# Quarters of w_v from ScalarE's DMA queue, attention scores in alternating row halves, and the last normalisation as ScalarE root and VectorE reciprocal

## Chip, cores and metric

One Trainium2 chip, all 8 of its cores. Each core works on 8 of the 64 graphs with its own copy of the program and talks to no other core. The metric is the device time in microseconds of the slowest core.

## The reference

Per graph there are 128 nodes of 512 numbers and a 128x128 adjacency matrix. In shortened form:

```python
h = relu(layernorm(x))                                    # 64 graphs, 128 x 512
edge = LN(attn(h @ Wq, h @ Wk, h @ Wv, adj.T) + h)        # n2e, 8 heads of 64
node = LN(h + attn(h @ Wq2, edge @ Wek, edge @ Wev, adj)) # e2n
f    = gelu(node @ W1 + b1) @ W2 + b2                     # 512 -> 2048 -> 512
out  = x + LN(node + f)                                   # LN: (x - m) / sqrt(v + 1e-5) * g + b
```

Every product has biases, every LN but the first a gain and a shift. Masked scores are set to minus infinity ahead of the softmax.

## The kernel before

The 8 graphs of a core are two groups (`GROUPS`) of four blocks (`GB`) of 128 rows. All engines walk through one list of steps (`program_steps`: `attention_steps(0)`, `attention_steps(1)`, `ffn_steps`), each engine issuing its own part of a step; semaphores join them. The order of the work is therefore the order of this list, written out by hand.

Large products run in a split form: each fp32 operand is stored as a high part of type fp32r and the rest, and TensorE (PE) makes three products of 512 columns for one (L1001 for the projections and the first half of the FFN, L1010 for its second half). The high part is a rounded copy made by ScalarE (ACT), VectorE (DVE) or GpSimd (POOL), the low part is a subtraction on DVE or POOL.

**The start.** SP's queue issues the four blocks of x (L504; blocks 0 and 1 into `x_row`, 2 and 3 into `h_row`), then the four quarters of w_v (L512, into the buffer `proj_q2`, which is a staging buffer as long as it isn't needed), w_q, the small columns and rows of biases, w_k, the masks. The buffers of w_v and w_q are used again, so SP issues w_q2 (second query weights, L514, also into `proj_q2`) only when the four low parts of w_v are made, and w_ek when those of w_q are. DVE takes the statistics of blocks 0 to 3 first (L796), then splits the quarters of w_v (L828, L822) and makes the low parts of the transposed h (`hT_lo`, L816). POOL makes the factors of each normalisation, ACT applies them and the relu (L672), PE transposes (L970), ACT copies the high part (L682). The first tile of PE is that of v for block 0; after it come four tiles of q and four of k, which need all four blocks of `hT`.

**Scores.** For each block of each attention layer (16 times in all) PE makes the scores of eight heads in two banks of four heads (L1045). A head has 64 channels, and these lie in partitions 0 to 63 for an even head (`par` 0) and 64 to 127 for an odd one (`par` 1). `SCORE_ORDER` sets the order of the pairs (j, par):

```python
SCORE_ORDER = ((0, 0), (1, 0), (0, 1), (2, 0), (1, 1), (3, 0), (2, 1), (3, 1))
```

The products are plain fp32, and the trace has two records, here called passes, for each of them. When j is 3 the bank is released to DVE, which adds the mask (L882), takes the maximum (L885) and subtracts it (L887).

**The end.** The last four FFN tiles are multiplied block by block (`late_down`, L1010), so that block b is done while PE works on b + 1. DVE adds the residual (L933), takes statistics and moments (L939, L946) and subtracts the mean times the gain (`centre`, L954). POOL makes 1/sqrt(v + eps) with an addition and a power (L658, L660). The last step (`out`) of blocks 0 and 1, the entries of `SHARED_OUTS`, is a scaling on ACT (L790) and an addition on POOL (L666); that of blocks 2 and 3 is one instruction on DVE (L962). SP stores each block (L578).

Of the kernel before, what the change touches and what calls it, by code (L numbers as in the profile page):

```python
# [26 lines left out]
ACT = mybir.ActivationFunctionType  # L27
# [3 lines left out]
P = 128  # L31
D = 512
KT = D // P
H = 8
HD = D // H
HU = H // 2
HV = HD + 1
GB = 4
GROUPS = 2
# [3 lines left out]
LN_EPS = 1e-5  # L43
# [20 lines left out]
SHARED_OUTS = tuple((GROUPS - 1, b) for b in range(GB - 2))  # L64
# [16 lines left out]
SCORE_ORDER = ((0, 0), (1, 0), (0, 1), (2, 0), (1, 1), (3, 0), (2, 1), (3, 1))  # L81
# [178 lines left out]
def ffn_steps():  # L260
# [41 lines left out]
    for b in range(GB):  # L302
        out.extend([("late_down", b), ("add_res", 1, b), ("stats", 1, b), ("moments", 1, b)])
        if b:
            out.append(("out", 1, b - 1))
        out.append(("centre", 1, b))
    out.append(("out", 1, GB - 1))
# [25 lines left out]
def build(nc, x, adj_by_layer, w, cols, bias_rows, n2, w1, w2, ffn_cols, ffn_rows, out):  # L333
# [10 lines left out]
    with ctx:  # L344
        def sb(name, shape, dt=F32, scope=ctx, align=32):
            return scope.enter_context(nc.sbuf_tensor(name, shape, dt, align_bytes=align))

        def sem(name):
            return ctx.enter_context(nc.semaphore(name))
# [11 lines left out]
        neg_half = sb("neg_half", [P, 1])  # L361
# [76 lines left out]
        s_bias_ev = sem("s_bias_ev")  # L438
# [61 lines left out]
        def _(sp):  # L500
# [4 lines left out]
            for i, kind in enumerate(W_ORDER):  # L505
                if i >= 3:
                    for k in range(KT):
                        wait_lo(sp, i - 3, k)
                pieces = w[kind].rearrange("(k p) n -> p k n", p=P)
                if i == 0:  # L510
                    for k in range(KT):
                        sp.dma_start(stage_of[kind][:, k, :], pieces[:, k, :]).then_inc(s_first[k], 16)  # L512
                else:
                    sp.dma_start(stage_of[kind], pieces).then_inc(s_stage[i % 3], 16)  # L514
                if i == 1:
                    sp.dma_start(col[:, :, :], cols).then_inc(s_const, 16)
                    sp.dma_start(bias_row["v"][:, :], bias_rows[0].partition_broadcast(P)).then_inc(s_const, 16)
                elif i == 2:
                    sp.dma_start(bias_row["ev"][:, :], bias_rows[1].partition_broadcast(P)).then_inc(s_bias_ev, 16)
                    for layer in range(2):  # L520
                        sp.dma_start(mask[layer][:, :, :], adj_v[layer][0]).then_inc(s_adj[layer], 16)
# [61 lines left out]
        def _(pool):  # L583
            nc.gpsimd.memset(ident[:, :], 0.0).then_inc(s_ident0, 1)
            nc.gpsimd.memset(neg_half[:, :], -0.5).then_inc(s_ident0, 1)
            pool.wait_ge(s_ident0, 2)
# [30 lines left out]
            for step in steps:  # L617
# [31 lines left out]
                elif step[0] == "moments":  # L649
# [4 lines left out]
                    if (g, b - 2) in SHARED_OUTS:  # L654
                        pool.wait_ge(s_scaled, b - 1)
                    else:
                        wait_alone(pool, s_out, n - 1)
# [11 lines left out]
        def _(act):  # L669
# [50 lines left out]

            for b in range(GB):
                relu_x(b, b, x_row if b < 2 else h_row)
                if b:
                    turn_hi("h", 0, b - 1)
# [11 lines left out]
            for step in steps:  # L736
# [48 lines left out]

                elif step[0] == "out" and step[1:] in SHARED_OUTS:
                    g, b = step[1:]
                    act.wait_ge(s_centred, g * GB + b + 1)
                    act.wait_ge(s_rstd_out, g * GB + b + 1)
                    nc.scalar.activation(n_row[g][b], n_row[g][b], ACT.Copy,  # L790
                                         scale=rstd_out[:, b % 2:b % 2 + 1]).then_inc(s_scaled, 1)

        @block.vector
        def _(dve):
# [76 lines left out]
            for step in steps:  # L871
# [75 lines left out]
                elif step[0] == "centre":  # L947
# [4 lines left out]
                    if n == 0:  # L952
                        dve.wait_ge(s_rows, 16 * 5)
                    nc.vector.scalar_tensor_tensor(n_row[g][b], n_row[g][b], mv_out[:, b % 2, 0:1], gain3,  # L954
                                                   ALU.subtract, ALU.mult).then_inc(s_centred, 1)
                elif step[0] == "out" and step[1:] not in SHARED_OUTS:
# [210 lines left out]
```

## Time and profile before

| what | value |
|---|---|
| median of 3 runs | 409.53 us (408.69 to 411.59) |
| the profiled execution's own time | 408.96 us |
| its span on the slowest core (core 2) | 407.0 us |
| spans of the eight cores | 405.2 to 407.0 us |
| PE busy | 391.9 us (96%) |
| DVE busy | 246.1 us (60%) |
| ACT busy | 172.4 us (42%) |
| POOL busy | 104.8 us (26%) |
| bytes moved | 30.55 MB, mean 75 GB/s |

The span reaches from the first to the last instruction of one core; the time of the execution is 1.96 us longer than that of the slowest core. PE is the bound by its share; ACT, DVE and POOL matter where PE waits for them or after PE's last product. The DMA engines are busy in the first 40 us and little after that.

### The profile page before, as it was taken

The page shows a single profiled execution, that of the slowest core. Times are in us where ns is not written, and L with a number is a line of the kernel's source. Part 1 is how long each engine was busy: PE and PEld are TensorE (multiplying, and loading weights), DVE is VectorE, ACT ScalarE, POOL GpSimd, SP SyncE. Part 2 cuts the span into 40 slices and gives each one's busy share as a digit, 9 for nine tenths or more (in the row PEclk, how much of TensorE's full clock was granted, in tenths as well). Part 3 has the DMA queues.
Part 4 walks back from the last instruction along what each step waited for, and adds up shares of the span by engine and source line. Part 5 has one row for each costly group of instructions (what it writes and reads, how often), then busy time and mean ns, then how long its engine had stood idle before and what let it go on. Part 6 is the DMA issues. An engine that isn't in the chain of part 4 may idle for free.

```text
span 407.0 us, 5866 instructions; the slowest of 8 cores (405.2 to 407.0 us)
## 1 busy us (share of the span) xinstructions
PE 391.9 (96%) x2132; PEld 328.1 (81%) x2132; DVE 246.1 (60%) x429; ACT 172.4 (42%) x306; POOL 104.8 (26%) x157
## 2 busy tenths in 40 slices
PE   7898999999999999999999999999999999999992
PEld 7686888878888888887888887788888888888881
DVE  3726888561566579965467875754972856313165
ACT  3447456635244557766735676432421011111110
POOL 4400033221023223231001233004940119800025
PEclk9999999999999999999999999999999999999997
DMA  8996000130003134261112412326100014000002
GB/s 205 237 256 233 2 27 28 27 103 0 2 26 101 56 105 104 82 185 48 53 52 77 130 54 77 119 64 186 48 1 0 27 52 129 2 0 2 0 0 104
DMA packets 18316, 30.55 MB, mean 75 GB/s; under 512 B 2032, under 2 KB 4080, under 8 KB 18288
## 3 DMA queue, kind: packets, MB, share of 16 engines
q1 hardware_dynamic: 18288, 30.18, 25.5%
q8 instruction: 17, 0.28, 0.3%
q14 instruction: 11, 0.09, 0.1%
HBM read 27.03 MB, written 3.15 MB: 74 GB/s over the span
## 4 chain that ended last, share of the span: by engine, by line
PE 79%; DMA 7%; DVE 6%; ACT 3%; POOL 2%; issue 1%; SPq 0%; POOLq 0%; DVEq 0%
PE bank L1001 45%; PE bank L1010 19%; PE bank L1067 6%; DMA proj_q<-in_w_q 4%; PE bank L1045 4%; PE bank L1054 4%; PE bank L970 2%; DMA h_row<-in_x 2%; ACT row L756 1%; DMA x_row<-in_ffn_w 1%; DVE w_v_lo L822 1%; POOL row L666 1%; ACT w_q_hi L701 1%; DVE peak L885 1%; DVE prob L887 1%
## 5 line engine op out<-in xcount | busy, mean ns | idle before, releaser
L632 POOL TENSOR_TENSOR row<-row,h_row 128x256 f32<-128x256 f32 x32 | 24.0, 749 | 129.2 <-DVE row L901 129.2
L783 ACT ACTIVATE proj_k<-bank,bias_up 128x512 f32<-128x512 f32 x24 | 16.6, 690 | 79.7 <-PE bank L1001 79.7
L1001 PE MATMUL bank<-hT_hi,w_q_hi 128*128 128x512 f32 x96 | 39.6, 413 | 0.7 <-DVE w_q_lo L822 0.4
L926 DVE CAST act_hi<-proj_k 128x512 fp32r<-128x512 f32 x24 | 15.0, 627 | 38.2 <-PE bank L1010 37.8
L1001 PE MATMUL bank<-hT_hi,w_q_lo 128*128 128x512 f32 x96 | 37.7, 393 | 0.0
L1001 PE MATMUL bank<-hT_lo,w_q_hi 128*128 128x512 f32 x96 | 37.4, 390 | 0.0
L750 ACT ACTIVATE prob<-prob 128x512 f32<-128x512 f32 x32 | 20.1, 629 | 32.3 <-DVE prob L887 32.3
L739 ACT ACTIVATE probT<-bank 128x512 f32<-128x512 f32 x32 | 19.1, 596 | 26.4 <-PE bank L1054 26.3
L882 DVE TENSOR_TENSOR prob<-bank,mask 128x512 f32<-128x512 f32 x32 | 21.9, 684 | 3.3 <-PE bank L1045 3.1
L658 POOL TENSOR_SCALAR var_out<-mv_out 128x1 f32<-128x1 f32 x8 | 5.1, 638 | 72.2 <-DVE mv_out L946 72.2
L887 DVE TENSOR_TENSOR prob<-prob,peak 128x512 f32<-128x512 f32 x32 | 22.4, 700 | 1.1
L928 DVE TENSOR_TENSOR act_lo<-proj_k,act_hi 128x512 fp32r<-128x512 f32 x24 | 22.4, 935 | 0.8
L885 DVE TENSOR_REDUCE peak<-prob 128x4 f32<-128x512 f32 x32 | 22.0, 686 | 1.1
L1001 PEld LDWEIGHTS bank<-hT_hi,w_q_hi 128*128 128x128 f32 x96 | 18.1, 188 | 5.2 <-POOL w_q_lo L606 1.2
L1001 PEld LDWEIGHTS bank<-hT_hi,w_q_lo 128*128 128x128 f32 x96 | 18.0, 188 | 4.1
L895 DVE RECIPROCAL recip<-bank 128x4 f32<-128x4 f32 x32 | 5.6, 174 | 25.7 <-PE bank L1067 25.6
L1001 PE MATMUL bank<-hT_hi,w_k_hi 128*128 128x512 f32 x48 | 19.5, 406 | 1.3 <-ACT proj_k L715 1.3
L1054 PE MATMUL bank<-ident,prob 128*128 128x128 f32 x128 | 20.2, 280 | 0.4 <-ACT prob L750 0.3
L1001 PEld LDWEIGHTS bank<-hT_lo,w_q_hi 128*128 128x128 f32 x96 | 18.1, 189 | 3.1
L1001 PE MATMUL bank<-hT_hi,w_k_lo 128*128 128x512 f32 x48 | 18.9, 393 | 0.0
L1001 PE MATMUL bank<-hT_lo,w_k_hi 128*128 128x512 f32 x48 | 18.7, 390 | 0.0
L1067 PEld LDWEIGHTS bank<-val_ev,probT 128*128 128x128 f32 x128 | 16.8, 191 | 1.3
(192 smaller groups left out, 1050.7 us busy)
## 6 DMA issues: line engine op xcount, KB each, us to landing
x_row<-in_ffn_w SPq DMA_DIRECT2D x32, 256.0 KB, 2.7
h_row<-in_x SPq DMA_DIRECT2D x18, 256.0 KB, 2.6
val_v<-in_x SPq DMA_DIRECT2D x8, 256.0 KB, 4.1
x_row<-in_x SPq DMA_DIRECT2D x6, 256.0 KB, 4.3
proj_q<-in_w_v SPq DMA_DIRECT2D x4, 256.0 KB, 7.0
proj_ek<-in_w_q SPq DMA_DIRECT2D x1, 1024.0 KB, 10.6
val_ev<-in_w_k SPq DMA_DIRECT2D x1, 1024.0 KB, 15.3
proj_q<-in_w_q SPq DMA_DIRECT2D x1, 1024.0 KB, 17.3
```

The lines of the kernel that those rows point to most:

```text
L632: nc.gpsimd.tensor_tensor(dst, dst, parity_heads(h_row[b % 2][:, :], par), ALU.add).then_inc(s_add, 1)
L739: nc.scalar.activation(probT[:, :], ps_probT[:, :], ACT.Copy).then_inc(s_pt_evac, 1)
L750: nc.scalar.activation(prob[unit % 2][:, :], prob[unit % 2][:, :], ACT.Exp, scale=SCALE).then_inc(s_exp, 1)
L783: nc.scalar.activation(act_f(f), ps_tile[n % 2][:, :], ACT.Gelu, bias=bias_up[:, t:t + 1]).then_inc(s_gelu, 1)
L882: nc.vector.tensor_tensor(dst, src, mask[layer][:, v // 2, :].unsqueeze(1).broadcast_to([P, HU, P]), ALU.add).then_inc(s_masked, 1)
L885: nc.vector.tensor_reduce(peak[:, unit % 2, :], dst, AX.X, ALU.max).then_inc(s_peak, 1)
L887: nc.vector.tensor_tensor(dst, dst, peak[:, unit % 2, :].unsqueeze(2).broadcast_to([P, HU, P]), ALU.subtract).then_inc(s_shift, 1)
L928: nc.vector.tensor_tensor(lo, act_f(f), hi.bitcast(F32), ALU.subtract).then_inc(s_act, 1)
L1001: last = nc.tensor.matmul(ps_tile[n % 2][:, :], lhsT, rhs, start=(k == 0 and i == 0), stop=(k == KT - 1 and i == 2))
L1010: mm = nc.tensor.matmul(ps_down[b][:, :], a[:, b * P:(b + 1) * P], c[t], start=(start and i == 0), stop=(stop and i == 2))
L1054: last = nc.tensor.transpose(ps_probT[:, j * P:(j + 1) * P], prob[unit % 2][:, j * P:(j + 1) * P], ident[:, :])
L1067: last = nc.tensor.matmul(ps_av[par][:, j * HV:(j + 1) * HV], probT[:, j * P:(j + 1) * P], (val_ev if layer else val_v)[:, b, 2 * j + par, ...
```

## The change

Three edits.

1. ACT issues the four quarters of w_v, ahead of all its other work, once POOL has cleared `ident` and `neg_half`. SP no longer issues them. ACT's first automatic table load now stands behind these issues.
2. `SCORE_ORDER` becomes (0,0), (0,1), (1,0), (1,1), ... : the two row halves in strict turns.
3. In the last normalisation of group 1, ACT takes the square root of v + eps and DVE its reciprocal, in place of POOL's addition and power. Block 2 joins `SHARED_OUTS`, and each block's reciprocal stands right behind its `centre` on DVE. Group 0 keeps POOL's form.

```diff
-SHARED_OUTS = tuple((GROUPS - 1, b) for b in range(GB - 2))
+SHARED_OUTS = tuple((GROUPS - 1, b) for b in range(GB - 1))
-SCORE_ORDER = ((0, 0), (1, 0), (0, 1), (2, 0), (1, 1), (3, 0), (2, 1), (3, 1))
+SCORE_ORDER = tuple((j, par) for j in range(HU) for par in range(2))
@@ ffn_steps
-        out.extend([("late_down", b), ("add_res", 1, b), ("stats", 1, b), ("moments", 1, b)])
-        if b:
-            out.append(("out", 1, b - 1))
-        out.append(("centre", 1, b))
-    out.append(("out", 1, GB - 1))
+        out.extend([("late_down", b), ("add_res", 1, b), ("stats", 1, b), ("moments", 1, b), ("centre", 1, b),
+                    ("invert", 1, b), ("out", 1, b)])
@@ SP
-                if i == 0:
-                    for k in range(KT):
-                        sp.dma_start(stage_of[kind][:, k, :], pieces[:, k, :]).then_inc(s_first[k], 16)
-                else:
+                if i > 0:
                     sp.dma_start(stage_of[kind], pieces).then_inc(s_stage[i % 3], 16)
@@ POOL
+            nc.gpsimd.memset(eps[:, :], LN_EPS).then_inc(s_ident0, 1)
+            pool.wait_ge(s_ident0, 3)
...
-                elif step[0] == "moments":
+                elif step[0] == "moments" and step[1] == 0:
@@ ACT
+            act.wait_ge(s_ident0, 2)
+            first_pieces = w["v"].rearrange("(k p) n -> p k n", p=P)
+            for k in range(KT):
+                nc.scalar.dma_start(stage_of["v"][:, k, :], first_pieces[:, k, :]).then_inc(s_first[k], 16)
...
+                elif step[0] == "moments" and step[1] == 1:
+                    n = GB + step[2]
+                    act.wait_ge(s_mv_out, n + 1)
+                    if step[2] == 0:
+                        act.wait_ge(s_ident, 1)
+                    act.wait_ge(s_rstd_out, n - 1)
+                    nc.scalar.activation(std_out[:, n % 2:n % 2 + 1], mv_out[:, n % 2, 1:2], ACT.Sqrt,
+                                         bias=eps[:, :]).then_inc(s_std_out, 1)
@@ DVE
+                elif step[0] == "invert":
+                    g, b = step[1:]
+                    dve.wait_ge(s_std_out, b + 1)
+                    if b >= 2:
+                        dve.wait_ge(s_scaled, b - 1)
+                    nc.vector.reciprocal(rstd_out[:, b % 2:b % 2 + 1], std_out[:, b % 2:b % 2 + 1]).then_inc(s_rstd_out, 1)
```

How the instructions stand. Names are those of buffers; line numbers of the changed kernel differ from those of the kernel before. ACT's first rows before:

```order
L672 ACT_TABLE_LOAD
L672 ACTIVATE x_row0<-x_row0,ln_next 128x512 [waits s_ln_x]
L672 ACTIVATE x_row1<-x_row1,ln_next 128x512 [waits s_ln_x]
L682 ACTIVATE hT_hi<-bank7 128x4x128 [waits s_turn_h0]
L672 ACTIVATE h_row0<-h_row0,ln_next 128x512 [waits s_ln_x]
```

and with the change:

```order
L716 DMA proj_q2<-in_w_v 128x512 [waits s_ident0]
L716 DMA proj_q2<-in_w_v 128x512 x3
L664 ACT_TABLE_LOAD
L664 ACTIVATE x_row0<-x_row0,ln_next 128x512 [waits s_ln_x]
L664 ACTIVATE x_row1<-x_row1,ln_next 128x512 [waits s_ln_x]
L674 ACTIVATE hT_hi<-bank7 128x4x128 [waits s_turn_h0]
```

Four DMA issues have come ahead of the table load and of the first relu; on SP the same four are gone between x and w_q.

PE's scores of the second block of a layer before (bank0 is the even half, bank1 the odd one):

```order
L1045 MATMUL bank0<-proj_k,proj_q 128x128 [waits s_masked]
L1045 MATMUL bank0<-proj_k,proj_q 128x128
L1045 MATMUL bank1<-proj_k,proj_q 128x128 [waits s_masked]
L1045 MATMUL bank0<-proj_k,proj_q 128x128
L1045 MATMUL bank1<-proj_k,proj_q 128x128
L1045 MATMUL bank0<-proj_k,proj_q 128x128
L1045 MATMUL bank1<-proj_k,proj_q 128x128 x2
```

and with the change:

```order
L1057 MATMUL bank0<-proj_k,proj_q 128x128 [waits s_masked]
L1057 MATMUL bank1<-proj_k,proj_q 128x128 [waits s_masked]
L1057 MATMUL bank0<-proj_k,proj_q 128x128
L1057 MATMUL bank1<-proj_k,proj_q 128x128
L1057 MATMUL bank0<-proj_k,proj_q 128x128
L1057 MATMUL bank1<-proj_k,proj_q 128x128
L1057 MATMUL bank0<-proj_k,proj_q 128x128
L1057 MATMUL bank1<-proj_k,proj_q 128x128
```

Before, two even products open the group and two odd ones close it; now the banks take turns throughout.

DVE's last rows before (blocks 2 and 3 of group 1):

```order
L954 SCALAR_TENSOR_TENSOR row2<-row2,mv_out,x_row1 128x512 [waits s_mv_out]
L933 TENSOR_TENSOR row3<-bank5,row3 128x512 [waits s_res,s_down]
L939 BN_STATS st_out<-row3 128x6 [waits s_mv_out,s_sum_out]
L946 BN_AGGR mv_out<-st_out 128x2 [waits s_bn_out,s_rstd_out,s_centred]
L962 SCALAR_TENSOR_TENSOR row2<-row2,rstd_out,val_v 128x512 [waits s_xb,s_rstd_out,s_centred]
L954 SCALAR_TENSOR_TENSOR row3<-row3,mv_out,x_row1 128x512 [waits s_mv_out]
L962 SCALAR_TENSOR_TENSOR row3<-row3,rstd_out,val_v 128x512 [waits s_xb,s_rstd_out,s_centred]
```

and with the change:

```order
L959 SCALAR_TENSOR_TENSOR row2<-row2,mv_out,x_row1 128x512 [waits s_mv_out]
L967 RECIPROCAL rstd_out<-std_out 128x1 [waits s_scaled,s_std_out]
L938 TENSOR_TENSOR row3<-bank5,row3 128x512 [waits s_res,s_down]
L944 BN_STATS st_out<-row3 128x6 [waits s_mv_out,s_sum_out]
L951 BN_AGGR mv_out<-st_out 128x2 [waits s_bn_out,s_rstd_out,s_centred]
L959 SCALAR_TENSOR_TENSOR row3<-row3,mv_out,x_row1 128x512 [waits s_mv_out]
L967 RECIPROCAL rstd_out<-std_out 128x1 [waits s_scaled,s_std_out]
L974 SCALAR_TENSOR_TENSOR row3<-row3,rstd_out,val_v 128x512 [waits s_xb,s_rstd_out,s_centred]
```

A reciprocal stands behind each `centre`, and the wide last step of block 2 is gone from between the rows of block 3. On ACT a table load, a root for each block and the scaling of row2 are new:

```order
L779 ACTIVATE proj_k<-bank3,bias_up 128x512 [waits s_act,s_tile]
L789 ACT_TABLE_LOAD [waits s_rstd_out,s_ident]
L789 ACTIVATE std_out<-mv_out,eps 128x1 [waits s_mv_out]
L795 ACTIVATE row0<-row0,rstd_out 128x512 [waits s_rstd_out,s_centred]
L789 ACTIVATE std_out<-mv_out,eps 128x1 [waits s_rstd_out,s_mv_out]
```

The table load stands behind the last gelu and ahead of the wait for the moments.

## Rows read from the trace of the kernel before

**Rows 1.** Spans of the cores, us from first to last instruction, mean granted clock.

```profile
core 2: 407.0 us, clock 0.993
...
core 6: 406.3 us, clock 0.994
```

**Rows 2.** The chain that ended last, shares of the span by engine.

```profile
PE 79%; DMA 7%; DVE 6%; ACT 3%; POOL 2%; issue 1%; SPq 0%; POOLq 0%; DVEq 0%
```

**Rows 3.** The chain that ended last, in order of time: start us, us, what.

```profile
2.10 6.44 DMA h_row<-in_x
...
15.22 17.31 DMA proj_q<-in_w_q
```

**Rows 4.** Timeline of DVE, first 17 us: start us, us, what [idle before <-releaser].

```profile
8.57 0.69 DVE L796 BATCH_NORM_STATS2 st_x<-h_row 128x6 f32<-128x512 f32 x1 [0.51 <-DMA h_row<-in_x]
...
9.46 0.39 DVE L828 CAST w_v_hi<-proj_q 128x512 fp32r<-128x512 f32 x1
...
15.72 1.29 DVE L822 TENSOR_TENSOR w_q_lo<-proj_ek,w_q_hi 128x512 fp32r<-128x512 f32 x2
```

**Rows 5.** Timeline of PE: first tile of q, and a k tile.

```profile
16.56 0.47 PE L1001 MATMUL bank<-hT_hi,w_q_hi 128*128 128x512 f32 x1 [0.41 <-DVE w_q_lo L822]
...
19.47 0.50 PE L1001 MATMUL bank<-hT_hi,w_q_hi 128*128 128x512 f32 x1 [0.28 <-POOL w_q_lo L606]
...
35.37 0.50 PE L1001 MATMUL bank<-hT_hi,w_k_hi 128*128 128x512 f32 x1 [1.28 <-ACT proj_k L715]
```

**Rows 6.** SP's issues: start us, us, queue, line, destination<-source, count.

```profile
2.58 1.86 SPq L512 DMA_DIRECT2D proj_q<-in_w_v  x4
```

**Rows 7.** Groups by line: busy us, mean ns of one, idle before and its releaser.

```profile
L672 ACT ACT_TABLE_LOAD x1 | 1.3, 1283 | 0.7 <-PEq L1157 0.7
...
L719 ACT ACTIVATE ln_cur<-ln_next 128x8 f32<-128x8 f32 x2 | 0.4, 200 | 0.0
...
L895 DVE RECIPROCAL recip<-bank 128x4 f32<-128x4 f32 x32 | 5.6, 174 | 25.7 <-PE bank L1067 25.6
```

**Rows 8.** Timeline of ACT, the first relu.

```profile
5.90 0.81 ACT L672 ACTIVATE x_row<-x_row,ln_next 128x512 f32<-128x512 f32 x1 [3.90 <-POOL ln_next L597]
```

**Rows 9.** DMA issued 3.99 us in (w_v's last quarter): size, us to landing.

```profile
proj_q<-in_w_v SPq DMA_DIRECT2D x1, 256.0 KB, 7.2
```

**Rows 10.** Windows, core 2: us, busy of PE, PEld, DVE, ACT, POOL, PEclk, DMA share, GB/s.

```profile
8.00:10.00 2.00, 1.71 (x15) 1.49 (x14) 1.36 (x5) 1.03 (x3) 1.29 (x4) 1.00 1.03 330
```

**Rows 11.** Timeline of DVE, last blocks.

```profile
393.60 0.69 DVE L933 TENSOR_TENSOR row<-bank,row 128x512 f32<-128x512 f32 x1
...
395.44 0.75 DVE L954 SCALAR_TENSOR_TENSOR row<-row,mv_out,x_row 128x512 f32<-128x512 f32 x1
...
399.04 0.69 DVE L933 TENSOR_TENSOR row<-bank,row 128x512 f32<-128x512 f32 x1
...
401.46 0.75 DVE L954 SCALAR_TENSOR_TENSOR row<-row,mv_out,x_row 128x512 f32<-128x512 f32 x1
402.72 0.75 DVE L962 SCALAR_TENSOR_TENSOR row<-row,rstd_out,val_v 128x512 f32<-128x512 f32 x1 [0.52 <-DVE row L954]
```

**Rows 12.** Timeline of PE, one group of scores, then its last passes in narrow windows.

```profile
56.22 1.26 PE L1045 MATMUL bank<-proj_k,proj_q 64*128 64x128 f32 x16
...
57.10 0.38 PE L1045 MATMUL bank<-proj_k,proj_q 64*128 64x128 f32 x3
...
57.21 0.27 PE L1045 MATMUL bank<-proj_k,proj_q 64*128 64x128 f32 x1
...
57.41 0.33 PE L1054 MATMUL bank<-ident,prob 128*128 128x128 f32 x1
```

**Rows 13.** Timeline of POOL: block 1's last step, and the last reciprocal root.

```profile
399.61 1.26 POOL L666 TENSOR_TENSOR row<-row,val_v 128x512 f32<-128x512 f32 x1
...
401.70 0.92 POOL L660 TENSOR_TENSOR rstd_out<-var_out,neg_half 128x1 f32<-128x1 f32 x1
```

**Rows 14.** Timeline of ACT, the last gelu.

```profile
387.93 0.69 ACT L783 ACTIVATE proj_k<-bank,bias_up 128x512 f32<-128x512 f32 x1 [2.03 <-PE bank L1001]
```

More of the change, by code:

```diff
@@ L360, in build @@
         val_v = sb("val_v", [P, GB, H, HV])
-        neg_half = sb("neg_half", [P, 1])
+        neg_half, eps, std_out = sb("neg_half", [P, 1]), sb("eps", [P, 1]), sb("std_out", [P, 2])
         col, ffn_col, bias_up = sb("col", [P, 6, KT]), sb("ffn_col", [P, 2, KT]), sb("bias_up", [P, FT])
@@ L437, in build @@
         s_const, s_ident0, s_ident, s_ones = sem("s_const"), sem("s_ident0"), sem("s_ident"), sem("s_ones")
-        s_bias_ev = sem("s_bias_ev")
+        s_bias_ev, s_std_out = sem("s_bias_ev"), sem("s_std_out")
         s_first = [sem(f"s_first{k}") for k in range(KT)]
@@ L585, in _ @@
             nc.gpsimd.memset(neg_half[:, :], -0.5).then_inc(s_ident0, 1)
-            pool.wait_ge(s_ident0, 2)
+            nc.gpsimd.memset(eps[:, :], LN_EPS).then_inc(s_ident0, 1)
+            pool.wait_ge(s_ident0, 3)
             nc.gpsimd.affine_select(out=ident[:, :], in_=ident[:, :], compare_op=ALU.not_equal, fill=1.0,
@@ L653, in _ @@
                     wait(pool, s_rstd_out, n)
[L654 to L657, printed above, removed]
+                    wait_alone(pool, s_out, n - 1)
                     nc.gpsimd.tensor_scalar(var_out[:, :], mv_out[:, b % 2, 1:2], LN_EPS, None, ALU.add).then_inc(s_var_out, 1)
```

## The prediction

> **What bounds the kernel now.** I read the spans of the cores first. The slowest core needs 407.0 us, the next one 406.3 [rows 1], so anything that only helps the slowest core is worth 0.7 us at most. The chain that ended last is 79% PE [rows 2]: from some 20 us to 399 us nearly all time is PE's own, and an edit pays where it shortens PE's row, moves its start, or shortens the tail behind its last product. The change touches these three places and nothing between. So I read the start (SP's issues, landings, DVE, PE), one of the 16 groups of scores, and the last 14 us.
>
> At the start the reader is to see a relay. The last block of x is issued 2.10 us in and lands at 8.54 [rows 3]; DVE starts its statistics at 8.57, goes on to w_v at 9.46 without a wait, works with hardly a gap, and reaches the first low part of w_q at 15.72 [rows 4]; PE starts the q tiles at 16.56, held by that [rows 5]. From the landing of the last block to the q tiles are 8.0 us.
>
> **Edit 1, w_v from ACT's queue.** Removed: four issues on SP, 1.86 us in all [rows 6], so w_q is issued at 2.6 in place of 4.5 us, and all behind it earlier. Added: four issues on ACT. Priced by SP's 0.47 each, they run from about 1.0 to 2.9 us, and the table load of 1.28 behind them [rows 7] ends near 4.2. ACT's first relu starts at 5.90 today, behind POOL's factors [rows 8], and its block can't land sooner than now, so the issues and the load stay hidden by 1.7 us. If that cover went, the first blocks would be late, but not the last one, which decides.
>
> What is moved past x is the point. Today x is whole at 8.54, and the last quarter of w_v, issued at 3.99, lands 7.2 later, at 11.2 [rows 3, 9]. Meanwhile the DMA engines are full (share 1.03, 330 GB/s [rows 10]): no spare bandwidth fetches w_v beside x. With two queues the same 2 MB come, and only the order is open; the trace has no case of two queues. Bounds for the last block of x: not before 8.54 if ACT's packets stood behind x, 11.2 if they come in equal turns from the start. Because nothing in the rows gives x a preference, I take near-equal turns with x a little ahead, since its first block is issued before ACT's first quarter: 10.9, or 2.4 us later. DVE's order puts all four statistics ahead of w_v, so it can't use quarters that land sooner; its relay moves whole, and the q tiles start at 16.56 + 2.4 = 19.0.
>
> The Trainium skill ("DMA: Bandwidth & Descriptors", section "Issuing engines are not separate DMA queues") says that DMAs started by different engines run on the same 16 DMA engines and interleave, and that issuing on several saves only the sequencer's time. By that rule the 1.86 us of issue are all that is gained and x pays for w_v; with it the sum is the one above, without it (x first) that of rival B. No row here shows two queues at once.
>
> Some of the 2.4 comes back. PE's products follow each other 0.227 us apart where nothing waits (12 for each block at the end, two blocks in 399.04 - 393.60 = 5.44 [rows 11]). In the first q tile nine of them, from 16.56 to 19.47 [rows 5], take 2.91 in place of 2.04, mostly for low parts that POOL makes. With w_q landing as before and PE 2.4 us later these parts are ready; of the 0.87 I leave 0.2 for the products that start slowly after a wait: -0.65. Net on an ordinary core **+1.8 us**. On core 2 PE also waits 1.28 us at 35.37 for ACT [rows 5], which was held by w_q2 landing at 15.22 + 17.31 = 32.53 [rows 3]. If that landing stays (17.31 us for 1 MB, where w_v's last quarter behind 1.75 MB took 7.2: it is bound by what is queued ahead, not by its issue), a later PE absorbs the wait: net +0.5 on core 2. Ends kept for the range: 0 less 0.3 (x unmoved, w_q a little sooner) and +3.0.
>
> **Edit 2, scores.** A group has 16 passes. Its rows show pairs: at the end two passes start together at 57.10, and one alone at 57.21; the next instruction starts at 57.41, 0.20 after it [rows 12]. Two halves thus run side by side, a pass each per 0.11 us, and the odd half, which got a late share of the order, has one pass left over. Strict turns put it into the free place: the last pair starts near 57.12, 0.09 sooner. 16 groups of 0.09 are -1.5; the first group of a layer waits for tiles, and two groups lie beside waits of PE for DVE, so I count 14: **-1.3 us**. Ends: 0 (PE makes up the place elsewhere) and -1.7 (0.11 x 16). Added wait: the second product now waits for the odd bank where the third did; DVE has read that bank before the group starts, since no wait stands in the row. If it had not, the even half would be held 0.1 us. Above nothing: the even bank is released by its eighth pass, as before, so DVE isn't later.
>
> **Edit 3, the end.** Block 3 today: residual 399.04, centre 401.46 (behind block 2's wide step), POOL's factor ends 401.70 + 0.92 = 402.62, last step 402.72 to 403.47 [rows 11, 13]. After: from residual to the end of centre DVE needs 2.59 (393.60 to 395.44 + 0.75 [rows 11]). A reciprocal of 128x4 takes 0.17 [rows 7], with its gap 0.20, so a block costs DVE 2.79 where PE delivers one every 2.72: three reciprocals put block 3's residual at 399.26. Centre ends at 401.85, the root (as ACT's 128x8 copy, 0.20 [rows 7]) is done beside it, the reciprocal ends 402.05, and the last step, with 0.1 for its wait, ends 402.9: **-0.55 us**. Block 2's way starts with its reciprocal near 399.2 and has a scaling on ACT (no wider than the relu's 0.81 [rows 8]) and an addition on POOL (1.26 [rows 13]): it ends near 401.3, ahead of block 3. The table load finds ACT idle between 388.62 [rows 14] and the first root near 392.8: 4.2 us for 1.28, free. Was it behind the wait for the moments, the first block would be 1.3 us late and blocks 2 and 3 with it, since DVE's reciprocal waits; the order shows it ahead. Ends: -1.0 (reciprocals hidden) and +0.3 (a 128x1 root and reciprocal of 0.4 each with their waits).
>
> **Sum.** Core 2: 407.0 + 0.5 - 1.3 - 0.55 = 405.65. Core 6: 406.3 + 1.8 - 1.85 = 406.25, now the slowest. With the 1.96 us around the span that is 408.2, against 408.96 of the profiled execution: -0.75. The runs' median is 0.57 above that execution; -0.75 from there is 408.8. I put the forecast between the two, at **408.5**.
>
> **Rivals.** *B: x is served first.* The last block lands at 8.54 as today and w_v behind it. Then the start gives -0.3, the wait of core 2 stays, and the time is 408.96 - 0.3 - 1.3 - 0.55 = 406.8. For it: x is issued first. Against: w_v's first quarter, near 1.0, is issued before x's last block at 2.10.
>
> *C, slower: the delay runs through w_q2.* SP issues w_q2 only when the low parts of w_v are made, at 15.22 today [rows 3]; with DVE 2.4 later that is 17.6. If the transfers ahead are done by then, w_q2 lands 2.4 later, ACT's split and PE's restart at 35.37 move with it, nothing is absorbed, and an unlucky core pays the whole of it. With x landing at the late end (+3.0): 408.96 + 3.0 - 1.3 - 0.55 = 410.1. It decides once the queue runs dry before 17.6 us; for it, w_q is issued 1.9 sooner, against it, 17.31 us for 1 MB tell of a long queue.
>
> *D: the turns give nothing.* If switching halves costs what the free place gives, edit 2 is 0 and the time 408.5 + 1.3 = 409.8. Against it: the middle of the group, where halves already alternate, keeps 0.11 a pair. By the Trainium skill ("TensorEngine Tiling (Array Packing)", "Key Properties") different tiles run loads and products in parallel; the pairs of this trace agree (two passes at 57.10).
>
> **How the numbers follow.** Forecast 0.42, B 0.26, C 0.18, D 0.14. About 1% (4.1 us) is what a measurement of this kernel tells from no change; no case alone reaches it. Faster by more needs B, a full tail and core 2's wait gone (406.8 - 1.3 - 0.45 = 405.0): 0.05. Slower by more needs C with a lower clock of PE in its longer pauses (PEclk is 1.00 today [rows 10]; at the half level 12 products of 0.23 would cost 2.7 more): 0.04. Range 406.4 to 410.6: below B by 0.4 for the size of the tail, above C by 0.5 for the spread of runs.
>
> **What would show it.** In the changed profile: DVE's fourth statistics near 10.9 and PE's q tiles near 19.0, with no waits for POOL's w_q_lo; 0.90 us between the first and the last pass of a group (now 0.99), with a pair at its end; a table load of ACT right behind the last gelu; DVE's last step ending 3.65 us after block 3's residual starts (now 4.43). Wrong if the fourth statistics stay near 8.6 (B), if PE waits longer than 1.3 us in a k tile (C), or if the groups keep a lone last pass (D).

## The result, and the profile after

The changed kernel takes 410.33 us (median of 20 runs, 409.79 to 410.9) against 409.38 for the kernel before (20 runs beside it): a ratio of 1.0021 with a 95% interval of 1.0012 to 1.0029. The profiled execution took 409.79 us, before 408.96. The forecast was 408.5. The time went up by 0.8 to 0.95 us where it should have gone down by 0.75.

In this document a stage is read on all eight cores and the median is given, since landings at the start shift single cores by a microsecond either way. The stages are the time to the start of the first score product, the time from there to the last score product, from that to the start of PE's last product, and the tail from there to the end of the span.

| stage, median of 8 cores, us | before | after | difference |
|---|---|---|---|
| start to first score | 39.46 | 41.49 | +2.0 |
| first to last score | 191.94 | 190.19 | -1.75 |
| last score to PE's last product | 165.71 | 169.37 | **+3.65** |
| tail | 8.32 | 6.56 | -1.75 |

The three stages that the change touches come out near the forecast or better. The fourth, in which no instruction of PE was changed, moved, added or removed, costs more than all of it. The medians of single stages don't add up exactly; the median span went from 405.85 to 407.58.

**The spans** of the cores (to be read against [rows 1]): before, core 2 was 0.7 above the next one; now it isn't the slowest.

```profile
core 2: 407.7 us, clock 0.998
core 3: 407.9 us, clock 0.996
core 4: 408.0 us, clock 0.996
...
core 6: 406.5 us, clock 0.996
```

**The start**, timelines of SP's and ACT's issues, of DVE, of POOL and of PE on core 4 (against [rows 4 to 6, 8]). Columns: start, duration, engine, line, operation, destination<-source, idle time before and its releaser.

```profile
2.57 0.47 SPq L508 DMA_DIRECT2D proj_ek<-in_w_q  x1
...
1.00 1.85 ACTq L716 DMA_DIRECT2D proj_q<-in_w_v  x4
2.88 1.28 ACT L664 ACT_TABLE_LOAD   x1 [2.88 <-issue]
6.47 0.81 ACT L664 ACTIVATE x_row<-x_row,ln_next 128x512 f32<-128x512 f32 x1 [2.32 <-POOL ln_next L592]
...
10.91 0.69 DVE L801 BATCH_NORM_STATS2 st_x<-h_row 128x6 f32<-128x512 f32 x1 [1.09 <-DMA h_row<-in_x]
...
18.00 2.37 DVE L827 TENSOR_TENSOR w_q_lo<-proj_ek,w_q_hi 128x512 fp32r<-128x512 f32 x2
...
18.05 3.46 POOL L601 TENSOR_TENSOR w_q_lo<-proj_ek,w_q_hi 128x512 fp32r<-128x512 f32 x2 [3.38 <-ACT w_q_hi L693]
...
18.82 0.47 PE L1013 MATMUL bank<-hT_hi,w_q_hi 128*128 128x512 f32 x1 [0.33 <-DVE w_q_lo L827]
...
20.42 0.50 PE L1013 MATMUL bank<-hT_hi,w_q_hi 128*128 128x512 f32 x1 [0.66 <-DVE w_q_lo L827]
```

The four issues take 1.85 us and the table load ends at 4.16, 2.3 ahead of the first relu: hidden, as priced. The fourth statistics start at 10.91 (forecast 10.9) and PE's q tiles at 18.82 (forecast 19.0). What is new stands in the rows at 18.0: DVE's two subtractions for w_q_lo take 2.37 in place of 1.29 [rows 4], because POOL's two run at the same time, and PE now waits for DVE in the first q tile.

**A group of scores**, timeline of PE on core 4 (against [rows 12]). The group takes 1.16 in place of 1.26, and the row after it starts 1.09 after the group's start, before 1.19. From the start of the first pass to that of the last are 0.89 us, before 0.99, in 15 of the 16 groups; the first group of all has 1.07, before 1.29.

```profile
56.72 1.16 PE L1057 MATMUL bank<-proj_k,proj_q 64*128 64x128 f32 x16
57.81 0.66 PE L1066 MATMUL bank<-ident,prob 128*128 128x128 f32 x4
```

**The FFN.** Here are groups of PE by line and shape, core 4, 320 to 390 us, of the kernel before and then of the one after: count, busy us, mean ns of one.

```profile
L1001 PE MATMUL bank<-nT_b_hi,w_k_hi 128*128 128x512 f32 x16 | 6.2, 389 | 0.0
...
L1010 PE MATMUL bank<-eT_hi,act_hi 128*128 128x512 f32 x16 | 6.2, 389 | 0.0
```

```profile
L1013 PE MATMUL bank<-nT_b_hi,w_k_hi 128*128 128x512 f32 x16 | 6.3, 394 | 0.0
...
L1022 PE MATMUL bank<-eT_hi,act_hi 128*128 128x512 f32 x16 | 6.3, 394 | 0.0
```

Names, shapes and counts are the same, nothing waits (0.0), and each product is 5 ns longer. The starts tell it better than the modelled ends: 233 ns from the start of one product to that of the next, before 227. On core 4, 528 products are of this kind; at 6.2 ns they are 3.3 us. Some 130 more, 12 at a time, stand right behind such ones and take 230 ns in the mean (the first nine are late, then they come at 227 again): 0.4 us. Together that is 3.7 of the 3.9 us that core 4 loses in this stage. It isn't the clock, which is granted in full. The row is a window of core 4 after: us, busy time of PE, PEld, DVE, ACT and POOL, granted clock, DMA share, GB/s.

```profile
310.00:320.00 10.00, 10.00 (x45) 8.14 (x44) 5.42 (x9) 0.80 (x2) 0.00 (x0) 1.00 0.00 0
```

**The end**, timelines of ACT and DVE and the store's issue, core 4 (against [rows 11, 13, 14]).

```profile
390.43 0.69 ACT L779 ACTIVATE proj_k<-bank,bias_up 128x512 f32<-128x512 f32 x1 [2.11 <-PE bank L1013]
391.13 1.28 ACT L789 ACT_TABLE_LOAD   x1
...
403.59 0.29 ACT L789 ACTIVATE std_out<-mv_out,eps 128x1 f32<-128x1 f32 x1 [1.12 <-DVE mv_out L951]
...
401.50 0.15 DVE L967 RECIPROCAL rstd_out<-std_out 128x1 f32<-128x1 f32 x1
401.75 0.69 DVE L938 TENSOR_TENSOR row<-bank,row 128x512 f32<-128x512 f32 x1
...
403.59 0.77 DVE L959 SCALAR_TENSOR_TENSOR row<-row,mv_out,x_row 128x512 f32<-128x512 f32 x1
404.28 0.15 DVE L967 RECIPROCAL rstd_out<-std_out 128x1 f32<-128x1 f32 x1
404.52 0.75 DVE L974 SCALAR_TENSOR_TENSOR row<-row,rstd_out,val_v 128x512 f32<-128x512 f32 x1
```

The table load is free, the root (0.29) is done beside centre, and from block 3's residual to the end of DVE are 3.52 us (4.43 before, 3.65 forecast). But the tail got shorter by 1.7, not 0.55. Half of that is in the last store, whose issue is read with its time to landing; q14 is the queue that the trace calls instruction. Of the kernel before, 402.2 to 404.8 us on core 4:

```profile
q14 instruction: 1, 0.01, 0.7%
issues: line engine op xcount, KB each, median us to landing
out<-row SPq DMA_DIRECT2D x1, 256.0 KB, 3.0
```

Of the kernel after, 405.2 to 407.5 us, there is no transfer of the instruction queue, and the store takes 2.2:

```profile
q1 hardware_dynamic: 205, 0.35, 41.9%
issues: line engine op xcount, KB each, median us to landing
out<-row SPq DMA_DIRECT2D x1, 256.0 KB, 2.2
```

### The profile page after: what moved, and what is told of

Read it like the earlier page. It is cut to its first block and busy times, and to the rows that moved or that the text cites. A ratio compares the mean times of both kernels' runs of the same rounds, so it can differ in the third digit from the quotient of the medians.

```text
span 408.0 us, 5868 instructions; the slowest of 8 cores (406.4 to 408.0 us)
## 1 busy us (share of the span) xinstructions
PE 393.0 (96%) x2132; PEld 326.3 (80%) x2132; DVE 247.9 (61%) x432; ACT 175.5 (43%) x312; POOL 102.2 (25%) x151
## 5 line engine op out<-in xcount | busy, mean ns | idle before, releaser
L931 DVE CAST act_hi<-proj_k 128x512 fp32r<-128x512 f32 x24 | 16.8, 701 | 35.5 <-PE bank L1022 34.9
L735 ACT ACTIVATE probT<-bank 128x512 f32<-128x512 f32 x32 | 19.1, 597 | 24.9 <-PE bank L1066 24.8
L1079 PEld LDWEIGHTS bank<-val_v,probT 128*128 128x128 f32 x128 | 16.7, 191 | 1.3
```

What stands on the lines that cost most here:

```text
L735: nc.scalar.activation(probT[:, :], ps_probT[:, :], ACT.Copy).then_inc(s_pt_evac, 1)
L931: nc.vector.tensor_copy(hi, act_f(f)).then_inc(s_act_hi, 1)
L1079: last = nc.tensor.matmul(ps_av[par][:, j * HV:(j + 1) * HV], probT[:, j * P:(j + 1) * P], (val_ev if layer else val_v)[:, b, 2 * j + par, ...
```

## Where the FFN's 3.65 us come from

**Theory A: addresses.** Edit 3 adds two small buffers, `eps` and `std_out`, 32 bytes of a partition each, in the middle of the kernel's buffers. All that is allocated behind them moves by 64 bytes, the large ones by 128. Offsets in a partition, modulo 256 bytes, before and after, as the order, sizes and alignments of the buffers in the two kernels give them:

```
                                          before   after
w_*_hi, w_*_lo, hT_hi, hT_lo, eT_hi, eT_lo   128     128
act_hi, act_lo, w2_end_hi, w2_end_lo         128       0
nT_b_hi, nT_b_lo                             128       0
```

Of the FFN's products 528 multiply one of the first row with one of the others (act with w_ek, w_ev and eT, whose buffers hold FFN weights by then; nT_b with w_q, w_k and w_v; w2_end with hT). In the changed kernel, where both operands moved, or neither, and no product of the first kind stands right before (core 4, 300.9 to 306.2 us: twelve of hT with w_q, twelve of w2_end with act), they are 227.5 ns apart. **Rivals:** another timing of the engines beside PE, or an effect of the three edits themselves.

**e2_pad64**: the kernel before and nothing else than 64 unused bytes.

```diff
+        sb("unused", [P, 16])        # behind neg_half
```

> The kernel before with 64 bytes of unused buffer behind neg_half and nothing else: the large buffers behind it move by 128 bytes, as in the changed kernel. Theory P: the FFN's products are 0.233 us apart in place of 0.227, the time rises by 2.5 to 3.2 us, ratio 1.006 to 1.008. Rival T: ratio 1.000.

Measured: 413.01 us, ratio 1.005 [1.0024, 1.0076], a little under the 1.006 to 1.008 that was expected; last score to last product 169.50 (before 165.71), 233 ns from product to product on all cores. None of the three edits is in it, so they are out as a cause. This run, e1_packed, e4_edits23 and e8_all128 were measured beside each other, and the kernel before took 410.88 us there, against 409.33 to 409.81 on the other occasions: their ratios are lower by 0.3 to 0.4% than the times would give against 409.38.

**e1_packed**: all three edits, with the new values in the 32 bytes of `neg_half`, so that no other buffer moves.

```diff
-        neg_half, eps, std_out = sb("neg_half", [P, 1]), sb("eps", [P, 1]), sb("std_out", [P, 2])
+        small = sb("small", [P, 4])
+        neg_half, eps, std_out = small[:, 0:1], small[:, 1:2], small[:, 2:4]
```

> The changed kernel, with eps and std_out put into the 32 bytes that neg_half already holds, so that every other buffer stands at its address of before. Theory P (placement: the two new small buffers pushed act_hi, act_lo, w2_end and nT_b by 128 bytes, and a product whose two operands differ modulo 256 bytes takes 233 ns in place of 227): PE's products in the FFN are 0.227 us apart again, the span from the first L1010-type product to the last shrinks by some 3.2 us, and the time falls by 2.5 to 3.2 us from the changed kernel's, to about 0.994 to 0.996 of before. Rival T (a late effect of the changed order or of the table load, not of addresses): nothing changes, ratio 1.002.

Measured: 407.39 us (406.9 to 407.79), ratio 0.9919 [0.9889, 0.995]; FFN stage 165.57, 227 ns. Against the changed kernel's 410.33 that is 2.9 us, less than the 3.8 of this stage; in the medians of the cores the scores' stage goes the other way, as told under "What each edit is worth". The same group as above is back at its old mean:

```profile
L1014 PE MATMUL bank<-nT_b_hi,w_k_hi 128*128 128x512 f32 x16 | 6.2, 389 | 0.0
```

**e8_all128**: is it the address itself or the difference? 128 unused bytes ahead of all buffers move everything alike.

```diff
+        sb("unused", [P, 32])        # ahead of the first buffer
```

> The kernel before with 128 unused bytes ahead of all buffers, so that all of them move by 128 and no two differ. If what counts is the difference between the two operands of a product: ratio 1.000 and 0.227 us. If what counts is each address by itself (a multiple of 256 is slow): the FFN and the projections are both slow, 0.233, and the ratio is 1.01 or more.

Measured: 410.05 us, ratio 0.9986 [0.9967, 1.0006], FFN stage 166.10, 227 ns. All operands now stand at 0 modulo 256 and nothing is slow: it isn't the address by itself, and what is left is the difference between the two operands of a product.

**e9_ntb128** and **e13_ntb256** move nT_b alone of the products' operands, by 128 and by 256 bytes.

```diff
+        sb("unused", [P, 32])        # e9: ahead of nT_b; e13: [P, 64]
```

> The kernel before with 128 unused bytes ahead of nT_b alone. If the difference between the operands of one product is what counts: the 192 products of the first FFN half of group 1 (nT_b against w_q, w_k, w_v) are 0.233 us apart, those of the second half and of group 0 stay at 0.227; some 1.2 us more, ratio 1.003. If every product near a misplaced buffer is slow: 3 us.

> The kernel before with 64 unused fp32 numbers per partition (256 bytes) ahead of nT_b alone; with 128 bytes there the products that load nT_b came 233 ns apart in place of 227, and the time rose by 0.25%. Theory A, what counts is the difference of the operands' addresses modulo 256 bytes: products of nT_b stay at 227 ns, and the time is that of the kernel before within 0.1%. Rival, any shift of nT_b against the other operand costs: 233 ns again and +0.25%. Either way the w_end products keep 227 ns.

Measured: with 128 bytes 411.11 us, ratio 1.0025 [1.0007, 1.0044]; the products that load nT_b are 233 ns apart, the others, of which some stand right behind them, 228; the stage takes 167.23. DVE's cast into act_hi, which is longer in the changed kernel, is as short here as before (621 ns for 627), so its timing isn't the cause either. With 256 bytes 409.38 us, ratio 0.9996 [0.9981, 1.0011], 227 ns for both. By line and shape, 320 to 390 us, core 4, e9_ntb128 first, then e13_ntb256:

```profile
L1002 PE MATMUL bank<-nT_b_hi,w_k_hi 128*128 128x512 f32 x16 | 6.3, 394 | 0.0
...
L1011 PE MATMUL bank<-eT_hi,act_hi 128*128 128x512 f32 x16 | 6.2, 390 | 0.0
```

```profile
L1002 PE MATMUL bank<-nT_b_hi,w_k_hi 128*128 128x512 f32 x16 | 6.2, 389 | 0.0
```

Theory A holds, and the rivals fall: a product of 512 fp32r columns here takes 6 ns (2.7%) more when its operands' offsets differ by 128 bytes modulo 256, and nothing more when they differ by 0. Why that is so no run shows, and other differences than 128 were not tried on the large operands.

## What each edit is worth

**e7_queue**, **e5_scores** and **e6_end** are the kernel before with one edit each (the end with its values packed, so that nothing moves); **e4_edits23** is e1_packed with w_v issued by SP again.

```diff
 # e4_edits23, against e1_packed
-            for k in range(KT):
-                nc.scalar.dma_start(stage_of["v"][:, k, :], first_pieces[:, k, :]).then_inc(s_first[k], 16)
+                if i == 0:
+                    for k in range(KT):
+                        sp.dma_start(stage_of[kind][:, k, :], pieces[:, k, :]).then_inc(s_first[k], 16)
```

> The kernel before with the first edit alone (w_v from ACT's queue). If the start's delay is passed on whole: first scores 2.0 us later on the middle core, ratio 1.004 to 1.005; if the slowest core absorbs its wait for w_q2, as predicted, the median rises by less, 1.001 to 1.004.

> The kernel before with the second edit alone (scores in strict turns). From the changed trace a group is 0.10 us shorter 16 times, and the first group of each projection waits 0.22 less: 1.3 (as predicted) to 1.8 us less, ratio 0.9955 to 0.997. If PE's time came back in later waits: 1.000.

> The kernel before with the third edit alone, addresses as before. By the changed trace 1.7 us less from PE's last product to the end of the span (6.6 in place of 8.35), ratio 0.996. By the predicted term (0.55 us): 0.9985. The trace is to show whether the store of block 3 lands sooner after its issue.

> The changed kernel without its first edit (w_v issued by SP again, ahead of w_q) and with the addresses of before. By the traces the start costs 2.0 us, the scores give 1.6 and the end 1.7. Theory P with these: 0.991 to 0.993 of before (3.0 to 3.6 us less), and 1.5 to 2 us less than the packed kernel. If the start's delay is absorbed elsewhere, it equals the packed kernel (0.995).

The last four columns are the stages of the first table, in us.

| kernel | us | ratio to before | first score | scores | FFN | tail |
|---|---|---|---|---|---|---|
| e7_queue (edit 1) | 410.42 | 1.0005 [0.9987, 1.0022] | 41.65 | 191.83 | 165.90 | 8.32 |
| e5_scores (edit 2) | 408.33 | 0.995 [0.993, 0.997] | 40.06 | 190.57 | 165.96 | 8.32 |
| e6_end (edit 3, packed) | 407.48 | 0.9937 [0.9915, 0.9959] | 39.84 | 191.92 | 166.01 | 6.75 |
| e4_edits23 (2 and 3, packed) | 405.94 | 0.9893 [0.9862, 0.9923] | 39.83 | 190.86 | 165.40 | 6.74 |

Edit 2 alone takes 1.4 us out of the scores' stage (forecast 1.3) and nothing elsewhere. PE's time in the score products falls from 19.2 to 17.5 us in every kernel with this edit, 1.7 us, more than was forecast, since all 16 groups are shorter. How much of it the stage shows differs: 1.06 in e1_packed and e4_edits23, 1.75 in the changed kernel. In e1_packed PE needs 0.7 us more than in the changed kernel around the products of probT and val_ev (12.3 against 11.6); e2_pad64, without edit 2, also has a stage 0.4 shorter than the kernel before. So the moved buffers seem to give a part back in this stage; no run was made to show it.

Edit 3 takes 1.6 out of the tail. Edit 1 moves the first score 2.2 us later and no later stage gives any of it back. Its whole cost, with the others in place, is e1_packed against e4_edits23, measured beside each other: 407.39 - 405.94 = 1.45 us. Its own ratio to the kernel before can't be told from 1; there the trace speaks, not the time.

## Why edit 1 gives nothing back

The forecast let 0.65 us come back, since the low parts that POOL makes would be ready. They aren't: POOL's w_q_lo waits for ACT's w_q_hi (3.38 us of waiting in the row above), and ACT comes to w_q_hi only when it has done with the last block of x. On core 1 of the changed kernel w_q has landed at 14.20, and ACT starts the split at 15.22, right behind its work on x. DVE and POOL then start their pieces together. From PE's first q product to the first score are 22.91 us, in the median of the cores, and 22.86 before: nothing came back.

**e11_q_dve**: edit 1 alone, all four pieces of w_q_lo on DVE.

```diff
-LO_BY = {"pool": [(1, 2), (1, 3)]}
+LO_BY = {"pool": []}
```

> Edit 1 alone, with the two pieces of w_q_lo that POOL makes given to DVE: DVE makes all four. With edit 1 alone DVE and POOL work side by side on w_q_lo, DVE's two take 3.3 us and POOL's two 3.0 us, where in the kernel before two took 1.3 and 2.6. Theory A, they slow each other: alone DVE needs 0.65 us for each, four in 2.6 us, from 18.3 to 20.9, and PE's waits in the q tile for w_q_lo are at most the 1.0 us of edit 1 alone; the first score comes as early as with edit 1 alone or up to 0.5 us sooner. Rival, a subtraction of this form is slow there for another reason (its operand is still being loaded, say): four take 4 us or more, and the first score comes 1 us or more later than with edit 1 alone. The whole time is within 0.2% of edit 1 alone in either case; the trace decides.

Timeline of DVE, core 4:

```profile
17.77 1.28 DVE L823 TENSOR_TENSOR w_q_lo<-proj_ek,w_q_hi 128x512 fp32r<-128x512 f32 x2
18.96 0.69 DVE L840 TENSOR_TENSOR val_v<-bank,bias_v 128x512 f32<-128x512 f32 x1
19.57 1.29 DVE L823 TENSOR_TENSOR w_q_lo<-proj_ek,w_q_hi 128x512 fp32r<-128x512 f32 x2
```

Two pieces take 1.28 us on every core, where with POOL beside it seven of eight cores of e7_queue have 2.37 or more. PE's waits for w_q_lo fall from 1.0 to 0.3 us, and from the first q product to the first score are 22.33 us in place of 22.91. Theory A holds: 0.58 us came back, where it had said up to 0.5. The first score comes at 40.91 in place of 41.65; the rest of that difference is x, which landed a little sooner in this execution. The time is 409.26 us, ratio 1.0001 [0.9988, 1.0013], not to be told from edit 1 alone. By the rule of the Trainium skill ("SBUF — State Buffer", section "Who interferes with whom"), a VectorE instruction with two inputs in SBUF contends with a GpSimd instruction that reads SBUF; the 1.28 and 2.37 us of these rows agree with it.

**e14_both** takes the same step in e4_edits23, where w_v comes from SP.

> Edits 2 and 3 with the two new buffers inside neg_half's, w_v issued by SP as before, and all four pieces of w_q_lo made by DVE. In the kernel before, POOL's two pieces take 2.6 us and end near 19.3 us, DVE's first two end at 16.9 and PE waits 1.1 us for POOL's. Theory A: DVE makes the other two behind val_v, from 17.4 to 18.7 us, so that PE waits about 0.6 us less in the q tile: the first score comes 0.3 to 0.6 us sooner than with edits 2 and 3 alone and the time is up to 0.5 us less (ratio to the kernel before about 0.988). Rival: the q tile is then held by something else (the next weight's pieces, or the landing of w_k), and the time is that of edits 2 and 3 alone, ratio 0.989.

Measured: 405.76 us (405.62 to 406.71), ratio 0.9913 [0.9895, 0.9932]; from the first q product to the first score 22.35 us against 22.85 in e4_edits23, slowest core of the profiled execution 403.5 against 404.0. The start moved as theory A says. Whether the time did can't be told: the two kernels ran on different occasions, and their times differ by 0.18 us.

## Why the tail lost 1.7 us and not 0.55

Counted from the start of PE's last product on core 4, DVE ends after 4.85 us before and after 3.96 with the change: 0.89 sooner. That it is more than 0.55 has a plain reason: the forecast let three reciprocals push block 3's residual back by 0.22, and in the trace the residual starts as soon as PE's bank is there, 0.43 after PE's last product began, before 0.42. That isn't owed to the slower products: in e6_end, where they have their old 227 ns, it starts at 0.45. There DVE's steps overlap a little:

```profile
398.24 0.15 DVE L967 RECIPROCAL rstd_out<-small 128x1 f32<-128x1 f32 x1
398.32 0.67 DVE L938 TENSOR_TENSOR row<-bank,row 128x512 f32<-128x512 f32 x1
...
400.13 0.96 DVE L959 SCALAR_TENSOR_TENSOR row<-row,mv_out,x_row 128x512 f32<-128x512 f32 x1
```

The sum of durations, 2.79 a block, was too long as a price. In the packed kernel the last centre takes 0.96 us where it has 0.77 in the changed one, and DVE ends 0.7 sooner than before, not 0.9; why, was not looked for.

The other 0.8 us are the last store: on core 4 it lands 2.96 us after its issue before, and 2.17 after. In the kernel before, on all eight cores, 141 of its 144 packets have landed by some 6.6 us after PE's last product began and the last at 7.2; at 6.5 one transfer of 8192 bytes of the instruction queue (q14) starts. On core 4 that transfer runs from 6.54 to 6.85, and the three late packets start at 6.85, 6.95 and 7.20, the first of them as it ends. In the changed kernel that transfer starts at 3.3 to 3.8, and the last packets of the last store land with the others. The store that is under way then is block 2's, issued at 2.6, and it is the one that is slow, with 2.6 to 3.0 us on the eight cores against 2.0 to 2.2 before. On core 4 (issues of 403 to 404.6 us):

```profile
out<-row SPq DMA_DIRECT2D x1, 256.0 KB, 3.0
```

**e10b_fetch** was to move that transfer, by seven more instructions in POOL's program.

```diff
-            nc.gpsimd.memset(ident[:, :], 0.0).then_inc(s_ident0, 1)
+            for i in range(8):
+                nc.gpsimd.memset(ident[:, 16 * i:16 * i + 16], 0.0).then_inc(s_ident0, 1)
```

> The kernel before with POOL's first memset (of ident) in eight pieces of 16 columns, so that every later instruction of POOL stands seven places further on. In the kernel before, a transfer of 8192 bytes of the instruction queue (q14) starts 6.5 us after PE's last product on every core; of the last store's 144 packets 138 have landed by then and the other six land 0.6 us later. In every kernel with the new end that transfer comes 3.1 us earlier, beside block 2's store. Theory A, the transfer is POOL's own code and it holds up what stands behind it on one DMA engine: it now comes earlier by 1 us or more, the last store lands 0.6 us sooner, and from PE's last product to the end of the span are 7.7 us in place of 8.3; the time is 0.6 us less (-0.15%). Rival, the transfer belongs to another engine or to the end of the program: it stays at 6.5 us and the tail at 8.3. Third, it moves but the six packets stay late: then they are late for another reason.

Measured: 410.35 us, ratio 1.0012 [0.9993, 1.0031], tail 8.35. The rival held. Two earlier transfers of that queue moved (on core 4 one from 64.6 to 61.1 us, one from 240.8 to 232.7), so these are probably POOL's; the last one still starts 6.5 us after PE's last product, and the store still takes 3.0. From 402.0 to 404.6 us, core 4:

```profile
q14 instruction: 1, 0.01, 0.7%
issues: line engine op xcount, KB each, median us to landing
out<-row SPq DMA_DIRECT2D x1, 256.0 KB, 3.0
```

But e11_q_dve, which has two more instructions on DVE and two fewer on POOL, moved it: it starts 5.1 to 5.5 us after the start of PE's last product, the last store takes 2.0 to 2.2, and the tail is 7.8 to 8.0 though DVE ends 0.37 later than before. Edit 1, which this kernel also has, doesn't move it: 6.5 in e7_queue. Since seven more on POOL had left it in place, the likely cause is DVE's number of instructions, and edit 3, which adds four reciprocals to DVE and takes one wide step off, would move it in the same way. That is argued, as edit 3 changes the programs of ACT and POOL too, and no run changes DVE's number alone.

The Trainium skill ("Runtime: NRT & Kernel Launch", section "Instruction fetch mechanics") says that a sequencer fetches its next instructions with a DMA of its own and that this is mostly hidden. The rows agree that such transfers go on through the whole program (on core 4 of the kernel before from 41.8 to 403.9 us); that this one wasn't hidden is what the 0.8 us suggest. That the transfer holds up three packets of the store is inferred, since the trace doesn't tell which DMA engine a packet took. For it speaks that the first of them starts as the transfer ends; that in each kernel in which it starts during the last store that store takes 2.9 to 3.1, in each in which it doesn't 2.0 to 2.2; and that in the changed kernel block 2's store is long in its place.

## Why the prediction was wrong

**The step that failed** is in its first paragraph: "The change touches these three places and nothing between." It counted instructions and waits and had no term for the addresses that two new buffers move. That term is +3.65 us in the stage, 528 products by 6.2 ns and what stands behind them, and 2.9 us in the whole time (410.33 against 407.39), and it alone turns the sign. With it taken out (e1_packed) the profiled execution takes 407.29, 1.67 below the 408.96 of before; the forecast for that execution was 0.75 below. The range, 406.4 to 410.6, holds both; the chance of 0.91 for no change beyond 1% went to the right case. No rival had this mechanism. That the time of rival C (410.1) is near the measured one says nothing for C.

**Edit 1.** The bandwidth was shared as the sum had it: the block of x at 10.9, the q tiles at 18.82 for 19.0 on core 4, so rival B is out. In the median of the cores the q tiles start 2.0 later, for 2.4. A later first score by 2.0 to 2.2 us was measured for +1.8. The term that failed is the -0.65 that should come back: it was argued that "with w_q landing as before and PE 2.4 us later these parts are ready", which left out that ACT stands between w_q and POOL, and is late with x. For core 2 it was +0.5, and its first score went from 41.04 to 41.53, with its wait of 1.28 us gone. The number came out, the way to it only in part. The forecast let w_q2's landing stay at 32.53. It was issued 2.1 later (17.36) and landed 6.2 sooner, at 26.29; over the cores it lands at 26.3 to 32.5 before and at 24.8 to 28.1 after. In e7_queue, with the same edit, core 2 has its first score at 42.47, so the +0.5 was luck as well. Rival C, a landing of w_q2 that moves with DVE and holds PE in a k tile, is out on all cores: no k tile has such a wait in the changed kernel.

**Edit 2.** -1.3 forecast, -1.4 alone in this stage and -1.7 in the score products themselves, pairs to the end of the group; rival D is out. The forecast counted 14 groups of 0.09, and all 16 are shorter, 15 by 0.10 and the first by 0.22. The -1.75 of the changed kernel's stage is not this edit's alone, as e1_packed has -1.06.

**Edit 3.** The direction, the hidden table load and the way of block 2 came out. The size didn't: -0.55 forecast, -1.6 to -1.75 measured. Of the missing microsecond 0.8 to 0.9 is the store's, whose time from issue to landing the sum took as fixed, and the rest the cost of three reciprocals, which was hidden.

**The sum.** Without the addresses these errors go both ways: edit 1 cost more, edit 3 gave more. Without edit 1, too, the two others are 405.94 us, 1.1% faster than the kernel before beside them (410.88 us) and 0.8% below its 409.38, and the best of these kernels together with e14_both.

## What to carry to other kernels

Before a change to a kernel that PE bounds, list the addresses of its matmul operands before and after: a buffer of a few bytes in the middle of the allocation can cost more than the edit gains, and a new scalar belongs in the padding of an old one or behind all others. When a stage that the change doesn't touch has moved, compare the mean of one instruction by shape before looking for waits, and try the suspected cause alone, in the kernel before. What is last on the critical path includes the last store: look at its time from issue to landing and at what else the DMA engines carry then.

## What the runs showed that was not expected

- The spacing of products depends on the difference of their operands' offsets: 227 ns at 0, 233 at 128 bytes modulo 256 (e2_pad64, e8_all128, e9_ntb128, e13_ntb256).
- DVE's cast from proj_k into act_hi also became longer when these buffers moved: 627 ns before in the mean, 701 after, 696 in e2_pad64, 628 in e1_packed, and 627 in e8_all128, where all moved alike. It isn't on the path, and its cause was not looked for.
- Two subtractions on DVE take 1.28 us alone and 2.37 beside POOL's; POOL's two take 3.46 beside DVE's and 2.60 in the kernel before.
- When a transfer of the instruction queue starts during the last store, that store lands 0.8 us later; with two instructions more on DVE and two fewer on POOL the transfer came 1.1 us sooner and the last store was short.
- Landings at the start differ from core to core and from execution to execution: w_q2 lands at 26.3 to 32.5 us on the eight cores of the kernel before.
